# A fused attention block on one core: the last steps of each pair moved between engines, and its matrix products cut into half-array pieces

### Which function is being tuned?

```python
def _gn(v, G=32, eps=1e-05):                 # first group norm, 2 channels per group
    ...
    return ((g - m) / jnp.sqrt(s + eps)).reshape(v.shape)

def _L0_conv_ref(x, ...):
    res = x
    xn = group_norm(x, gn1_w, gn1_b, 32)
    qkv = jnp.einsum('oc,bchw->bohw', qkv_w, xn) + qkv_b[None, :, None, None]
    q, k, v = jnp.split(qkv, 3, axis=1)      # 8 heads of 16, n = 256 pixels
    q_norm = jax.nn.softmax(q * scale, axis=-1)   # over the pixels
    k_norm = jax.nn.softmax(k, axis=-2)           # over a head's 16 channels
    context = jnp.einsum('bhdn,bhen->bhde', k_norm, v)
    out = jnp.einsum('bhde,bhdn->bhen', context, q_norm)
    out = jnp.einsum('oc,bchw->bohw', out_w, out) + out_b[None, :, None, None]
    out = group_norm(out, gn2_w, gn2_b, 1)        # one group: a whole image
    return out + res

x = x + _L0_conv_ref(_gn(x), ...)
```

### What does the change do?

The kernel is written anew for the same mathematics. Part by part:

- **No stacked form.** All pairs take the f32 form with 64 rows per image. `w_hi`, `w_lo`, `split`, `xt` and their transfers and passes are gone. The bias of the keys and values is one 512-column fp32r product per image, at 64 rows each, ahead of the data; the two images alternate.
- **Half-width context.** Context and folds are 64 x 64 pieces: heads 0 to 3 in the lower half of the array, 4 to 7 in the upper. The mask pass reads 128 columns and not 256. The context, the folds and the output of a pair share one bank; the last pair uses a freed bank of `kv_ps`.
- **Mean by the matrix.** The output weights get a 65th column, their sum over the channels, over the image's size. `means` multiplies that column of the folded matrix by the queries' sums, which gives the mean of the output without a pass over it. `bn_stats`, `bn_aggr` and `centre` are gone.
- **Variance by ScalarE.** `squares` is one ACT pass over the bank with the minus mean as shift and the accumulator on.
- **The end of a pair.** `residual` moves from ACT to POOL. For pairs 0 to 3 (`DIRECT = 4`, which now means this) the shift of POOL's pass holds the mean's part as well (`bias_o`), and `finish` reads the output's bank itself. For pairs 4 to 7 ACT makes a centred copy `oc`, which frees the bank, and `finish` reads that.
- **Start.** x comes in three transfers (1, 3 and 4 pairs) and not four; the weights are SP's second transfer; DVE sets `ones` (128 columns now) and makes `xn` of pairs 0 and 1. The split of the bias is done on four rows at once.

```diff
-GROUPED = ((0, 1), (1, 3), (3, 5), (5, 8))
-DIRECT = 2
+GROUPED = ((0, 1), (1, 4), (4, 8))
+DIRECT = 4
+WARM = (7, 4, 7, 4, 6, 1)
...
@@ POOL
+            def residual(p):
+                pool.wait_ge(rest_ready, 1)
+                shift = of(rest0, p)
+                if p < DIRECT:
+                    pool.wait_ge(bias_o_ready, p + 1)
+                    shift = of(bias_o, p % 2)
+                nc.gpsimd.tensor_scalar(skip[:, p, :], x_sb[:, p, :], of(coef_p, p), shift,
+                                        ALU.mult, ALU.add).then_inc(skip_ready, 1)
...
@@ ACT
+            def squares(p):
+                act.wait_ge(out_done, p + 1)
+                act.wait_ge(nb_ready, p + 1)
+                wait(act, var_done, p - 1)
+                nc.scalar.activation(osq[:, r, :], o_of(p)[:, 0:PIX], ACT.Square, bias=of(nb, r),
+                                     accum_out=of(ssq, r)).then_inc(ssq_ready, 1)
+
+            def centred(p):
+                if not DIRECT <= p < PAIRS:
+                    return
+                nc.scalar.activation(oc[:, r, :], o_of(p)[:, 0:PIX], ACT.Identity,
+                                     bias=of(nb, r)).then_inc(oc_ready, 1)
...
@@ PE
+            def bias(p):
+                wait(pe, vs_ready, p - 1)
+                for image in range(2):
+                    nc.tensor.matmul(kv_ps[r][:, image, :, :, :, :], ones[rows(image), :],
+                                     bsplit[rows(image), KV].unsqueeze(1).broadcast_to(
+                                         [CHANNELS, CHUNKS, 2 * HIDDEN]), ...)
...
+            def context(p):
+                pe.wait_ge(vs_ready, p + 1)
+                if p < PAIRS - 1:
+                    if p - 2 < DIRECT:
+                        wait(pe, res_ready, p - 1)
+                    else:
+                        pe.wait_ge(ve_ready, p - 1)
+                if p < 2:
+                    pe.wait_ge(pow_ready, 2 * p + 1)
+                for image in range(2):
+                    for chunk in range(CHUNKS):
+                        for t in range(TILES):
...
+                            ins = nc.tensor.matmul(context_of(p)[part, image, :], vs[:, r, cols], ek[:, r, cols], ...)
...
+            for i in range(1, PAIRS - 1):
+                folds(i - 2)
+                if i > 1:
+                    queries(i)
+                means(i - 2)
+                outputs(i - 2)
+                bias(i + 1)
+                keys_values(i + 1)
+                variance(i - 2)
+                if i == 1:
+                    group_average(2)
+                context(i - 1)
...
@@ DVE
+            def output_scale(p):
+                dve.wait_ge(gn2_ready, p + 1)
+                nc.vector.tensor_scalar(of(coef_o, r), of(orstd, r), par[:, GN2_W:GN2_W + 1], None,
+                                        ALU.mult).then_inc(coef_o_ready, 1)
+                if p < DIRECT:
+                    dve.wait_ge(coef_o_ready, p + 1)
+                    nc.vector.tensor_scalar(of(bias_o, r), of(coef_o, r), of(nb, r), of(rest0, p), ALU.mult,
+                                            ALU.add).then_inc(bias_o_ready, 1)
...
+            for i in range(2, PAIRS - 1):
+                key_max(i)
+                variance_eps(i - 3)
+                mask_context(i - 2)
+                if i == 3:
+                    group_coefficients(2)
+                    residual_coefficients()
+                key_shift(i)
+                output_scale(i - 3)
+                key_norm(i - 1)
+                scale_values(i - 1)
+                finish(i - 3)
+                minus_mean(i - 2)
+                query_max(i)
+                query_norm(i - 1)
+                if i == 2:
+                    group_variance(2)
+                    residual_variance()
```

More of the change, by code:

```diff
@@ new lines, in queries @@
+            def queries(p):
+                if not there(p):
+                    return
+                r = p % 2
+                wait(pe, qexp_ready, p)
+                pe.wait_ge(b_ready, 1)
+                pe.wait_ge(w_ready, 1)
+                pe.wait_ge(scales_ready, 1)
+                for image in range(2):
+                    nc.tensor.matmul(q_ps[:, image, 0, :], bsplit[rows(image), Q], scales[rows(image), 0:PIX],
+                                     start=True, stop=False, skip_group_check=True)
+                for image in range(2):
+                    nc.tensor.matmul(q_ps[:, image, 0, :], w_f[rows(image), Q], xn[rows(image), r, :],
+                                     start=False, stop=True, skip_group_check=True).then_inc(q_done[image], 1)
@@ L605, in _ @@
-            variance(4, 1)
-            pe.wait_ge(tt_ready, PAIRS - 2)
-            outputs(4, 1)
-            centre(4, 1)
-            variance(5, 0)
+            queries(0)
+            warm_up(WARM[2], early)
+            bias(1)
+            keys_values(1)
+            queries(1)
+            warm_up(WARM[3], o_ps[0][:])
+            for i in range(1, PAIRS - 1):
+                folds(i - 2)
[9 more added lines that the diff above has]
+                context(i - 1)
@@ new lines, in _ @@
+            folds(PAIRS - 3)
+            queries(PAIRS - 1)
+            pe.wait_ge(ve_ready, PAIRS - 3)
+            warm_up(WARM[4], o_of(PAIRS - 2))
+            context(PAIRS - 2)
+            means(PAIRS - 3)
+            outputs(PAIRS - 3)
+            warm_up(WARM[5], kv_ps[0][:, 1, :, :, :, :])
+            context(PAIRS - 1)
+            folds(PAIRS - 2)
+            variance(PAIRS - 3)
+            folds(PAIRS - 1)
+            means(PAIRS - 2)
+            outputs(PAIRS - 2)
+            means(PAIRS - 1)
@@ L611, in _, with raw_stats @@
+            outputs(PAIRS - 1)
+            variance(PAIRS - 2)
+            variance(PAIRS - 1)
         @block.vector
         def _(dve):
-            def raw_stats(g, first, last):
-                dve.wait_ge(x_in[g], DMA)
-                for p in range(first, last):
-                    nc.vector.bn_stats(xstat[:, p, :], x_sb[:, p, :]).then_inc(xstat_ready, 1)
+            nc.vector.memset(ones[:].bitcast(F32), 1.0).then_inc(ones_ready, 1)
+            def raw_stats(p):
+                dve.wait_ge(x_in[group_of(p)], DMA)
+                nc.vector.bn_stats(xstat[:, p, :], x_sb[:, p, :]).then_inc(xstat_ready, 1)
@@ L855, in _ @@
[L855 to L856 removed]
+            key_shift(0)
             group_coefficients(1)
[L858 to L870 removed]
@@ L920 @@
-GN_STEPS = 6
-LOOPS = False
-WARM = (5, 6, 2, 2, 4, 2)
+            affine(1)
+            query_max(0)
+            output_bias()
+            sum_output_weights()
+            raw_stats(4)
+            mean_output_weights()
+            key_max(1)
+            key_shift(1)
+            key_norm(0)
+            scale_values(0)
+            query_max(1)
+            for p in range(5, PAIRS):
+                raw_stats(p)
+            channel_moments(2)
+            query_norm(0)
+            for i in range(2, PAIRS - 1):
[16 more added lines that the diff above has]
+                    residual_variance()
@@ new lines, in _ @@
+            key_max(PAIRS - 1)
+            variance_eps(PAIRS - 4)
+            mask_context(PAIRS - 3)
+            key_shift(PAIRS - 1)
+            query_max(PAIRS - 1)
+            key_norm(PAIRS - 2)
+            scale_values(PAIRS - 2)
+            query_norm(PAIRS - 2)
+            last_key_sums()
+            key_norm(PAIRS - 1)
+            scale_values(PAIRS - 1)
+            mask_context(PAIRS - 2)
+            minus_mean(PAIRS - 3)
+            query_norm(PAIRS - 1)
+            mask_context(PAIRS - 1)
@@ L925 @@
+            output_scale(PAIRS - 4)
+            finish(PAIRS - 4)
+            variance_eps(PAIRS - 3)
+            minus_mean(PAIRS - 2)
+            output_scale(PAIRS - 3)
+            finish(PAIRS - 3)
+            minus_mean(PAIRS - 1)
+            variance_eps(PAIRS - 2)
+            variance_eps(PAIRS - 1)
+            output_scale(PAIRS - 2)
+            finish(PAIRS - 2)
+            output_scale(PAIRS - 1)
+            finish(PAIRS - 1)
 def kernel(**inputs):
```

936 lines of the change are left out of this document (389 added, 547 removed).

### What does the profiler show before the change?

The page is one execution under the profiler, slowest core; times in us unless marked ns, Lnnn a source line. Parts: engine busy times, 40 slices in busy tenths (PEclk is TensorE's granted clock), DMA queues, the critical chain, the costliest instruction groups (busy, mean ns, idle before and its releaser), DMA issues. The chain is left out here.

```text
span 61.3 us, 1167 instructions
## 1 busy us (share of the span) xinstructions
PE 51.1 (83%) x315; PEld 39.3 (64%) x315; DVE 48.9 (80%) x178; ACT 33.1 (54%) x88; POOL 27.0 (44%) x54
## 2 busy tenths in 40 slices
PE   0899999898896998999999999999999749854300
PEld 0768856464383975977986996995994536832300
DVE  0039689999999999879979979979977999856430
ACT  0080330649151971978968968946943895092120
POOL 6003148029808964558558568462570300060120
PEclk9999999999999999999999999999999999998555
DMA  0799200003111231230440440522020000202202
GB/s 0 196 346 382 84 0 0 0 0 86 45 45 25 61 86 39 57 86 21 107 128 14 117 131 0 125 58 84 5 75 16 0 0 0 86 0 86 86 0 86
DMA packets 4602, 4.24 MB, mean 69 GB/s; under 512 B 626, under 2 KB 4596, under 8 KB 4596
## 3 DMA queue, kind: packets, MB, share of 16 engines
q1 hardware_dynamic: 4160, 3.67, 21.2%
q10 hardware_dynamic: 436, 0.50, 2.5%
HBM read 1.55 MB, written 1.05 MB: 42 GB/s over the span
## 5 line engine op out<-in xcount | busy, mean ns | idle before, releaser
L424 PE MATMUL c_ps<-ones 128*128 128x512 f32 x21 | 9.1, 567 | 1.7 <-POOL ones L243 1.7
L476 PEld LDWEIGHTS c_ps<-ek,vs 128*128 128x128 f32 x64 | 7.7, 191 | 3.8 <-DVE vs L747 2.7
L476 PE MATMUL c_ps<-ek,vs 128*128 128x128 f32 x64 | 9.2, 287 | 0.9 <-DVE vs L747 0.7
L286 POOL TENSOR_TENSOR orstd<-ve,minus_half 128x1 f32<-128x1 f32 x8 | 4.4, 551 | 12.1 <-DVE ve L812 12.1
L328 ACT ACTIVATE xn<-x_sb,coef_b,coef_a 128x256 f32<-128x256 f32 x8 | 4.8, 594 | 7.9 <-DVE coef_b L663 5.7
L248 POOL TENSOR_TENSOR rstd<-pow_in,minus_half 128x4 f32<-128x4 f32 (+2 forms) x4 | 4.1, 1018 | 10.7 <-DVE pow_in L642 10.7
L367 ACT ACTIVATE fold<-c_ps,rq 128x64 f32<-128x64 f32 x16 | 4.1, 310 | 6.0 <-PE c_ps L487 5.9
L354 ACT ACTIVATE eq<-q_ps,nqmax 128x256 f32<-128x256 f32 x16 | 7.3, 463 | 0.0
L386 ACT ACTIVATE tt<-o_ps,tm,par_avg 128x256 f32<-128x256 f32 x8 | 4.4, 564 | 4.8 <-DVE ve L812 4.8
L344 ACT ACTIVATE ek<-ek 128x512 f32<-128x512 f32 x8 | 5.0, 631 | 3.6 <-DVE ek L714 3.4
L706 DVE TENSOR_REDUCE kmx<-kv_ps 128x32 f32<-128x512 f32 x8 | 5.5, 683 | 1.9 <-PE kv_ps L447 1.9
(11 more groups left out here) (74 smaller groups left out, 117.1 us busy)
## 6 DMA issues: line engine op xcount, KB each, us to landing
xt<-split SPq DMA_DIRECT2D x24, 64.0 KB, 2.0
out_dram<-res SPq DMA_DIRECT2D x8, 128.0 KB, 1.7
x_sb<-x_dram SPq DMA_DIRECT2D x2, 256.0 KB, 4.0
x_sb<-x_dram SPq DMA_DIRECT2D x1, 384.0 KB, 4.8
w_all<-weights_dram ACTq DMA_DIRECT2D x1, 224.0 KB, 3.6
mats<-matrices_dram ACTq DMA_DIRECT2D x1, 192.0 KB, 4.6
x_sb<-x_dram SPq DMA_DIRECT2D x1, 128.0 KB, 2.5
par_avg<-params_dram ACTq DMA_DIRECT2D x1, 66.5 KB, 2.6
```

Source lines behind the costliest of these rows:

```text
L424: nc.tensor.matmul(to, ones[:, 0:128], ones[:], start=True, stop=True, skip_group_check=True)
L476: ins = nc.tensor.matmul(ctx_ps[:, image * HIDDEN:(image + 1) * HIDDEN], vs[:, r, cols], ek[:, r, cols], start=(blk == 0), stop=(chunk == ...
```

### How long did it take before?

| what | value |
|---|---|
| median of three runs | 63.11 us |
| the profiled execution's own time | 63.15 us |
| its span (first to last instruction) | 61.3 us |
| PE busy | 51.1 us, 83% |
| DVE busy | 48.9 us, 80% |
| ACT busy | 33.1 us, 54% |
| POOL busy | 27.0 us, 44% |

### Faster or slower?

Faster: a run takes 3.7% less time than it did.

The changed kernel is faster. Its profiled execution takes 60.59 us, with a span of 58.8; before it was 63.15 and 61.3. Twenty runs have a median of 62.91 (60.56 to 69.09) beside 63.42 for the kernel before (62.34 to 64.74, 20 runs), and the ratio is 0.9626, 95% interval 0.9581 to 0.9670. The median stands above the profiled time since TensorE's granted clock was lower on average in 14 of the 20 runs (0.83 to 0.96, against 0.98 to 0.99 in the six runs of 60.56 to 60.65), and the ratio leaves these runs out.

The account below looks back on a forecast made before the run. The middle was taken as bound by a loop across DVE and PE, 4.6 us per pair. Stretches of -4.5, +2.9, -0.3 and -1.2 sum to -3.1, from 63.15 to 60.0 us; forecast 59.0 to 61.2, overall range 58.0 to 62.7.

Parts of the forecast that it names:

- each stretch: The kernel's time in four parts, split at key_max of pairs 2, 4 and 7: -4.5, +2.9, -0.3, -1.2 us.
- To key_max(2): Start of the kernel: DVE's work reordered, key_max of pair 2 at 17.5 us, 4.5 earlier.
- Key_max(2) to (4): Rounds 2 and 3: postponed work and a wait for POOL's power make 12.0 us, giving back 2.9.
- The loop: Middle rounds: chain from mask through DVE and PE back to the next mask, 2.3 + 2.3 = 4.6 us per pair.
- the small gain: Three rounds from key_max of pair 4 to that of pair 7: 3 x (4.6 - 4.69) = -0.3 us.
- the first rival: Middle rounds: loop shorter than added up, PE's 4.2 us counts, total 58.3 us; chance 0.22.
- DVE idle 0.5 ahead of the mask: Sign of a right forecast in the middle rounds: period 4.6 us, with this wait released by the context.
- POOL's pass over x: Middle rounds, ahead of finish: taken as 0.73 us, hidden behind key_norm and scale_values.
- The second rival: POOL's pass over x lasts 1.33 us, loop 0.25 longer in four rounds, start worse by 0.8: 61.8 us; chance 0.16.
- The slower rival: PE's halves do not overlap in context and folds: context 0.92, folds 0.45, total 63.9 us; chance 0.11.
- The end: From key_max of pair 7 to the last pass: 12.85 us instead of 14.04, a gain of 1.2.

Follow-up runs that it names:

- Experiments 4 and 7: Changed kernel; 4: residual_coefficients and first output_scale behind scale_values in round 3, fastest run 60.04; 7: residual's power and coefficients in two halves, median 58.96, ratio 0.9296.
- Experiment 1: Changed kernel plus one statistics pass on DVE in rounds 3 to 6: period 4.73 us in the idle place, 5.04 inside the loop.
- experiment 3: Changed kernel with the variance product split into two 64-column products: period 4.52 us, median 61.93 us, ratio 0.9676 to the kernel before.
- experiment 2: Changed kernel with variance behind the context on PE and variance_eps behind the mask on DVE: period 4.73 us, fastest run 60.40 us.

### Why was the prediction right, and what was mis-sized?

The forecast was 60.0, the profiled execution is 60.59. The kernel gained 2.5 us of span instead of 3.1. The mechanism of each stretch stood as told, with one way round the loop overlooked; these terms were off.

- *To key_max(2)*: forecast 17.5, measured 17.93. Two errors partly cancel. The terms of DVE's work in the forecast add up to 5.4 + 1.4 + 2.0 + 0.6 + 0.2 = 9.6, which behind 8.0 to 8.4 gives 17.6 to 18.0 and not the 17.5 that was written down; measured are 9.25 from the first key_max (8.68) to the third. Ahead of it xn came at 6.87 and not 6.6, and key_max at 8.68 and not at 8.0 to 8.4. The other trace of the same kernel has 8.28 and 17.54. That it meets the forecast so well is in part luck, as 9.6 was too much; what makes the 0.39 between the traces is in the last section.
- *Key_max(2) to (4)*: 5.33 and 6.62 for the two rounds, forecast 5.4 and 6.6. The power of 8 columns lasts 1.65 as worked out from 0.16 a column, and DVE's wait is 1.18 (about 1.1). Experiments 4 and 7 confirm it as the cause.
- *The loop*: forecast 4.6, measured 4.72. From start to start, the way on PE has bias 0.33, keys with their change of shape 0.96, variance 0.31, all as forecast; context to mask is 0.76, not 0.68; output_scale 0.43, not 0.38; the rest is hundredths. That is 0.12 a round, 0.4 in three. This mis-sized term alone turns the small gain into none. Experiment 1 shows that it is a loop; PE's 4.17 and DVE's 4.1 of work are 4.16 and 4.09 in the window, so the first rival (58.3) had about the right work and the wrong limit. The match is closer than it means: the window counts every record to its end, the forecast counted from start to start.
- *DVE idle 0.5 ahead of the mask* was named as a sign and isn't there. DVE is idle ahead of key_max instead (0.42), for the keys that PE makes just before variance and context; key_max and variance_eps then last until 40.08, when the context (its end at 39.43 + 0.69 = 40.12) is nearly there. So keys to key_max to mask is a second way, which the forecast did not see. The mask starts 0.26 behind variance_eps, and 0.07 behind it in experiment 3, where nothing but DVE's order holds it: the second way is 0.19 shorter, which fits the 0.20 by which the period fell there.
- *POOL's pass over x*: 0.56 (POOL's row at 27.52), not the 0.73 of a two-operand pass. It starts 1.50 behind the mask and finish follows at 2.22, so it is hidden at 0.56 and would just have been at 0.73. The second rival (61.8) failed on its price of 1.33.
- *The slower rival* needed 0.92 for the context. It is 0.69 from first start to last end, 16 records in 8 steps, the first of 0.107 us and the others of 0.058, the two halves of a step 6 to 7 ns apart in the trace. The halves do overlap. The 62 ns per MATMUL that the Trainium skill, TensorE: Matmul & The Clock Gate, section "Wait — 56ns, not 53.3ns?", gives for decoding in software would have made 0.99, as an estimate; the trace has 29 ns a record in the steady steps, so this case is not that one.
- *The end*: -1.41, forecast -1.2. The last variance_eps comes 11.08 behind key_max(7) (forecast 11.2), and the last pass ends 1.55 behind that (1.65), so a tenth was counted too high on either side of it.

### What carries over to other kernels?

Where two busy engines both fall below the period, look for a loop that passes through both, add it up row by row, and test it with a spare pass put once inside and once outside it. A step taken out of such a loop pays only if what it fed does not stand in the loop as well (experiment 2); a change of the array's shape within it is worth removing even at the price of more products (experiment 3). Before and after such a step, look for the way that is nearly as long: here one lay 0.19 below. A long power of many columns on POOL, asked for in one piece when one pair's worth is needed, is best cut and issued where POOL is free.
